# A five-stage decoder pipeline: reordering the work inside each engine's slots, and moving the big weight loads to SyncE

## The edit

In `pass_a`: the order of several calls in the bodies of TensorE, ScalarE, VectorE and GpSimd, with the PSUM turn adapted (`k3` ahead of `q0` and `c`). SyncE issues the big weight loads, after the first `x` and the vectors; ScalarE issues the front weights before it waits for the vectors; the fourth spread of each sequence is issued in the next round, after the loads. No computation is added or removed. A line that is both removed and added was moved.

```diff
@@ -305,7 +305,7 @@
             [sem(f"D{n}_free") for n in range(ND)],
-            [("q0", X_), ("c", S_), ("k3", X_), ("oR", M_),
+            [("k3", X_), ("q0", X_), ("c", S_), ("oR", M_),
              ("q1", X_), ("v1", X_), ("v2", X_), ("v3", X_),
@@ -408,12 +408,13 @@
     def body(f, s, a, b, e):
-        if f is not None:
+        if f is not None and not (isinstance(f, int) and f == 0):
             load_x(f)
...
         if s is not None:
+            spread_v(s, 3)
             spread_v(s, 4)
@@ -425,15 +426,21 @@
         if f is not None:
             store_v(f)
-            for u in range(4):
+            for u in range(3):
                 spread_v(f, u)
+    load_x(0)
     for k, name in vectors:
...
     sp.dma_start(gate[:], w["L0_xattn_gate"].partition_broadcast(P)).then_inc(vectors_in, 16)
+    for tile, name in loads:
+        sp.dma_start(tile[:], w[name].rearrange("(c p) n -> p c n", p=P)).then_inc(loaded, 16)
+    for tile, name in ((gnw, "L0_attn_gn_w"), (gnb, "L0_attn_gn_b")):
+        sp.dma_start(tile[:], w[name].rearrange("h i -> (h i)").partition_broadcast(P)).then_inc(loaded, 16)
+    sp.dma_start(bout[:], w["L0_xattn_b_out"].partition_broadcast(P)).then_inc(loaded, 16)
     rounds(sp, body)
@@ -494,11 +501,11 @@
         if s is not None:
             r_times_k(s)
+        if f is not None:
+            power(0, f)
...
             head_power(a)
-        if f is not None:
-            power(0, f)
@@ -517,22 +524,17 @@
 def _(act):
-    act.wait_ge(vectors_in, N_VECTORS)
-    act.activation(tgate[:], gate[:], ACT.Tanh).then_inc(tanh_gate, 1)
     for tile, name in front_loads:
...
     act.dma_start(wB[:], w["L0_attn_wB"]).then_inc(front_in, 16)
+    act.wait_ge(vectors_in, N_VECTORS)
+    act.activation(tgate[:], gate[:], ACT.Tanh).then_inc(tanh_gate, 1)
     act.wait_ge(const_made, N_CONST)
...
     act.activation(by_head[:], s_bank[0][:, 0:P], ACT.Copy).then_inc(head_made, 1)
-    for tile, name in loads:
-        act.dma_start(tile[:], w[name].rearrange("(c p) n -> p c n", p=P)).then_inc(loaded, 16)
-    for tile, name in ((gnw, "L0_attn_gn_w"), (gnb, "L0_attn_gn_b")):
-        act.dma_start(tile[:], w[name].rearrange("h i -> (h i)").partition_broadcast(P)).then_inc(loaded, 16)
-    act.dma_start(bout[:], w["L0_xattn_b_out"].partition_broadcast(P)).then_inc(loaded, 16)
     def evacuate(use, b, dst, scale=1.0):
@@ -659,17 +661,18 @@
         if b is not None:
             turned_cross(b)
-            queries(b, 0)
         if e is not None:
             turned(e, 6, 0)
+            softmax(e, 7, 0)
+        if b is not None:
+            context_keys(b, 3)
...
         if e is not None:
-            softmax(e, 7, 0)
             turned(e, 6, 1)
...
         if b is not None:
-            context_keys(b, 3)
+            queries(b, 0)
@@ -734,11 +737,12 @@
         if b is not None:
             weights(b, 3)
+        if b is not None:
+            softmax(b, 4, 0)
+            turned(b, 3, 0)
+            softmax(b, 4, 1)
         if a is not None:
             hidden(a, 0)
-        if b is not None:
-            turned(b, 3, 0)
-        if a is not None:
             hidden(a, 1)
@@ -747,8 +751,6 @@
         if b is not None:
             heads_out(b, 1)
-            softmax(b, 4, 0)
-            softmax(b, 4, 1)
@@ -999,18 +1001,18 @@
         if isinstance(a, int) and a == 0:
             fold_gate()
+        if e is not None:
+            head_max(e, 7)
...
             scans(s, 0)
+            read_state(s, 0)
         if e is not None:
-            head_max(e, 7)
+            head_rec(e, 7)
         if s is not None:
             own_token(s)
-            read_state(s, 0)
         if f is not None:
             front_stats(f)
-        if e is not None:
-            head_rec(e, 7)
@@ -1039,6 +1041,8 @@
         if a is not None:
             group_norm(a)
+        if e is not None:
+            last_add(e)
@@ -1047,16 +1051,16 @@
         if b is not None:
             head_max(b, 2)
-        if e is not None:
-            last_add(e)
-            last_stats(e)
+        if f is not None:
+            mixes(f, "w")
...
         if f is not None:
-            mixes(f, "w")
             mixes(f, "v")
+        if e is not None:
+            last_stats(e)
@@ -1069,8 +1073,6 @@
         if s is not None:
             read_state(s, 4)
-        if e is not None:
-            last_norm(e)
@@ -1078,14 +1080,17 @@
         if f is not None:
             mixes(f, "g")
+        if b is not None:
+            head_max(b, 4)
...
             scans(s, 5)
-        if b is not None:
-            head_max(b, 4)
-        if s is not None:
             read_state(s, 5)
             gate_(s)
+        if e is not None:
+            last_norm(e)
+        if f is not None:
+            mixes(f, "k")
@@ -1097,23 +1102,21 @@
         if f is not None:
-            mixes(f, "k")
+            mixes(f, "r")
         if b is not None:
             head_rec(b, 5)
+        if a is not None:
+            ffn_out(a)
...
         if a is not None:
-            ffn_out(a)
+            cross_norm(a)
         if s is not None:
             read_state(s, 7)
-        if f is not None:
-            mixes(f, "r")
-        if a is not None:
-            cross_norm(a)
@@ -1338,20 +1341,19 @@
         if e is not None:
             scores(e, 7)
+            turn_weights(e, 6, 0)
+        if b is not None:
+            context_keys(b, 3)
+        if a is not None:
+            outputs(a, 7)
+        if e is not None:
+            turn_weights(e, 6, 1)
...
         if e is not None:
-            turn_weights(e, 6, 0)
-        if a is not None:
-            outputs(a, 7)
+            weigh(e, 6)
         if s is not None:
             own_token(s)
-        if e is not None:
-            turn_weights(e, 6, 1)
-        if b is not None:
-            context_keys(b, 3)
-        if e is not None:
-            weigh(e, 6)
```

## The computation

```python
# block 1, attn: recurrent attention, 16 heads of 16
h = rms_norm(layernorm(x)); xx = shift(h) - h
r, k, v, g = (h + xx*mu_r) @ Wr, ... ; decay = exp(-exp(w0 + tanh((h + xx*mu_w) @ wA) @ wB))
for t: o_t = r_t . (S + u * k_t v_t);  S = decay_t * S + k_t v_t
o = group_norm(o) * silu(g);  z = h0 + o @ Wo;  x = x + z + gelu(rms_norm(z) @ w1) @ w2
# block 2, xattn: 16 heads of 64, 256 queries, 256 context rows
q = (layernorm(x)*gamma + beta) @ w_q;  k, v = split(ctx @ w_kv)
x = x + (softmax(q k^T / 8) v @ w_out + b_out) * tanh(gate)
# then: quantised FFN, a state-space block, attention over ctx, a quantised linear layer
```

## Baseline

| | |
|---|---|
| median of 3 runs | 2267.19 us (2263.22 to 2270.71) |
| the profiled execution: time, span | 2269.2 us, 2267.5 us |
| granted TensorE clock, mean | 0.918 |
| TensorE matmul (PE) busy | 1869.6 us (82%) |
| VectorE (DVE) busy | 1590.0 us (70%) |
| ScalarE (ACT) busy | 1166.9 us (51%) |
| GpSimd (POOL) busy | 465.7 us (21%) |
| one exponential of a softmax step on ScalarE (L632, 512 of them, four for a pair of heads), mean | 474 ns |

### Its profile

One profiled execution on the slowest core, in us unless ns is written; L12 is line 12 of the kernel. 1 busy time (PEld: TensorE's weight loads), 2 busy tenths in 40 slices (PEclk: granted clock), 3 DMA queues, 4 the chain that ended last, 5 costly groups with the idle time before them and its releaser, 6 DMA issues. The chain is left out here.

```text
span 2267.5 us, 32583 instructions
## 1 busy us (share of the span) xinstructions
PE 1869.6 (82%) x10164; PEld 1330.0 (59%) x10172; DVE 1590.0 (70%) x3107; ACT 1166.9 (51%) x2841; POOL 465.7 (21%) x324
## 2 busy tenths in 40 slices
PE   3468999999999998999999899989884657888885
PEld 2245676676667666766766666766652224555553
DVE  2977685777877677776767878664224876888886
ACT  1114656565665656656565665655663433343442
POOL 0022122121212212121221312111000002433332
PEclk9678999999999999999999999999986878888888
DMA  5322222221222222222222221210002100101100
GB/s 190 100 68 66 57 66 59 59 60 56 69 65 67 53 61 54 64 61 66 67 52 62 58 73 56 57 41 19 5 15 75 47 28 19 42 28 35 34 28 28
DMA packets 72125, 125.31 MB, mean 55 GB/s; under 512 B 5530, under 2 KB 52612, under 8 KB 71812
## 3 DMA queue, kind: packets, MB, share of 16 engines
q1 hardware_dynamic: 67028, 116.46, 18.7%
q10 hardware_dynamic: 5040, 8.13, 1.0%
HBM read 103.60 MB, written 16.78 MB: 53 GB/s over the span
## 5 line engine op out<-in xcount | busy, mean ns | idle before, releaser
L864 DVE TENSOR_TENSOR_SCAN a_state<-a_dT,a_state 128x256 f32<-128x256 f32 x512 | 350.5, 747 | 31.1 <-ACT a_dT L582 24.7
L459 POOL TENSOR_TENSOR a_rstd<-a_var,a_mhalf 128x2 f32<-128x2 f32 x80 | 114.2, 1427 | 942.8 <-DVE a_var L929 551.1
L632 ACT ACTIVATE a_ex<-a_S,a_nmax 128x256 f32<-128x256 f32 x512 | 237.2, 474 | 43.0 <-DVE a_nmax L940 42.8
L641 ACT ACTIVATE a_ex<-a_ex,a_erec 128x256 f32<-128x256 f32 x512 | 217.6, 502 | 76.8 <-DVE a_erec L945 76.8
L651 ACT ACTIVATE a_exT<-a_X 128x512 f32<-128x512 f32 x256 | 152.5, 596 | 167.4 <-PE a_X L1297 166.2
L945 DVE RECIPROCAL a_erec<-a_esum 128x4 f32<-128x4 f32 x128 | 22.3, 174 | 267.1 <-ACT a_ex L632 267.1
L940 DVE TENSOR_REDUCE a_nmax<-a_S 128x2 f32<-128x512 f32 x256 | 162.1, 674 | 53.3 <-PE a_S L1283 53.3
L1283 PE MATMUL a_S<-a_xkT,a_xqT 64*128 64x256 f32 x1024 | 150.1, 413 | 32.3 <-ACT a_ex L632 32.3
L1297 PE MATMUL a_X<-a_ident,a_ex 128*128 128x128 f32 x1024 | 161.3, 282 | 17.4 <-ACT a_exT L651 9.0
L856 DVE TENSOR_TENSOR a_state<-a_state,a_kT 128x1024 f32<-128x1024 f32 x128 | 155.3, 1214 | 21.0 <-ACT a_kT L539 12.2
L875 DVE TENSOR_TENSOR a_rS<-a_state,a_rT 128x1020 f32<-128x1020 f32 x128 | 155.7, 1217 | 4.7 <-PE a_O L1211 3.8
(11 more groups left out here) (296 smaller groups left out, 3620.3 us busy)
## 6 DMA issues: line engine op xcount, KB each, us to landing
a_state<-v_scratch SPq DMA_DIRECT2D x128, 512.0 KB
a_x<-in_x SPq DMA_DIRECT2D x16, 256.0 KB, 6.7
v_scratch<-a_vT SPq DMA_DIRECT2D x16, 256.0 KB, 2.1
a_xm<-in_x SPq DMA_DIRECT2D x16, 256.0 KB, 6.1
a_cx<-in_ctx SPq DMA_DIRECT2D x16, 256.0 KB, 6.2
a_xr<-a_xw SPq DMA_DIRECT2D x16, 256.0 KB, 2.4
x_scratch<-a_x SPq DMA_DIRECT2D x16, 256.0 KB, 6.0
y_scratch<-a_y SPq DMA_DIRECT2D x16, 256.0 KB, 2.2
```

The costliest lines, as they stand in the source:

```text
L632: ins = act.activation(ex[n % 4][:, t, :], s_bank[i][:, t * T:(t + 1) * T], ACT.Exp, bias=nmax[:, n, t:t + 1], accum_out=esum[:, n, t:t + 1])
L641: ins = act.activation(ex[n % 4][:, t, :], ex[n % 4][:, t, :], ACT.Copy, scale=erec[:, n, t:t + 1])
L864: ins = dve.tensor_tensor_scan(state[u % 4][:, k, :], dT[:, u // NJ, :], state[u % 4][:, k, :], 0.0, ALU.mult, ALU.add)
```

## Expected

The prediction took TensorE to set the pace in the full rounds, busy 829 of 900 us. From 2267 us it took 69 for the rounds and 8 for the start, giving 2190 us, range 2168 to 2224.

## Timing with the edit

The edit saved 5.8% of the run time.

The changed kernel takes 2137.35 us (median of 4 runs, 2132.91 to 2139.39), the one before 2268.95 us beside it: a ratio of 0.942, 95% interval 0.939 to 0.945. The profiled execution spans 2137.7 us (2267.5 before) at a mean granted clock of 0.929.

What follows compares the result with a forecast made beforehand.

Steps and rivals of the forecast that it cites:

- TensorE sets the pace, and its four waits go away: Full rounds: waits at the gated turn, scores, queries and key projection shrink, up to 7.0 us a round.
- What comes back: Full rounds: weighing of pair 3 should wait about 1 us, others may open; net gain 5.3 of 7.0 us.
- the term of 5.3 us a round over 13 rounds: Rounds where the reordered stages meet: net gain of 5.3 us each, 69 us in all.
- Some 13 rounds: The number of rounds in which the reordered stages meet, used to multiply the 5.3 us.
- The start: 8 us: Kernel start: without ScalarE's DMA issues the chain starts over 10 us earlier, store and spreads queue; 8 us gained.
- The way to a slower time: Full rounds and start: TensorE waits elsewhere 8 us a round, start gains nothing, about 2280 us; slower chance 0.04.

## Review

### Why the prediction was right in its direction and too small

The main cause of the gain is the order of the calls inside the slots: alone it saves 114.9 of the 131.6 us, and a full round takes 91.7 us (98.2 before) with and without the new start. In the full rounds it works by taking away TensorE's returning waits, and with them the fall of its clock: over twelve rounds 59.9 us less waiting and 23.9 us less lost to the clock, against 82.9 us gained.

The forecast counted 77 us: 5.3 a round over 13 rounds, 69, and 8 for the start. Of the 54.6 us that it missed, some 30 lie in the filling and draining rounds, some 14 in the full rounds (82.9 against 69), and 9.5 in the start.

- **TensorE sets the pace, and its four waits go away.** Right: each of the four waits (3.4, 1.7, 1.5 and 0.4 us a round) is gone from the trace.
- **What comes back.** The forecast named one new wait of about 1 us, at the weighing of pair 3, and took 1.7 us off in all. The weighing of pair 3 waits 0.59 us; with other weighings (up to 0.93 us) the waits left in twelve rounds are 29.4 us, 2.5 us a round. By waits alone a round gains 59.9 / 12 = 5.0 us, near the 5.3 that were counted.
- **The step that failed: the term of 5.3 us a round over 13 rounds, worked out from waits alone.** A full round gained 6.9 us (82.9 / 12), and the fall of the clock behind the waits was put at nothing. Before the change the granted clock fell from 2.4 to 1.2 GHz behind the 3.37 us wait in ten of twelve rounds, and in three behind a wait of 1.7 us; 23.9 us were lost to it in twelve rounds, 2.0 a round, and none after. That the idling is the cause was shown by seven useless matmuls set into the wait: behind it the clock then fell in no round, and the kernel before became 18.4 us faster. The clock of 0.98 that the forecast quoted for 900 us of full rounds, and did not price, was this loss: 0.02 of 900 us is 18 us. Four steps that take 3.3 us after the change took 4.9 us behind the wait (from the first one's start to the last one's end). The Trainium skill, "TensorE: Matmul & The Clock Gate", section "HAM oscillation — how this bites in real kernels", describes a loop whose waits throttle TensorE each time, so that every pass pays for slow matmuls on top of the wait. This trace agrees on the extra price, but not on every pass paying it: ten of twelve did.
- **"Some 13 rounds", and nothing else of the pipeline.** Failed, and by the largest amount: filling and draining rounds count too. The orders alone brought 12.9 us before the first full round and 17 us after the last. In the filling TensorE's waits over 0.25 us fell from 105.1 to 92.8 us with the orders alone, 7.1 us of it where the first norm's turn waits for VectorE; which move did that was not tried. In the three draining rounds the waits fell from 36.8 to 22.3 us, while the clock lost 13.7 us both before and after the change. There TensorE had waited 10.3 us in three waits of up to 4.4 us for the exponentials of pair 4; with only those exponentials put back behind the GELUs, these three waits were back, and the changed kernel became 28.4 us slower (32.1 in the profiled execution, 7.9 of them in these rounds).
- **The start: 8 us.** Under-sized: alone it saved 17.5 us. In the changed kernel the first turned norm came 15.8 us earlier, and store and spreads did queue behind the big loads: the first spread was issued 6.9 us after the store, 2.2 before, and the first recurrence step came 10.5 us earlier. What the forecast left out is the next load: the second sequence's `x` was there 14.3 us earlier (45.0 against 59.4 us). The earlier issue of the spreads gives 11.1 us of this; the other 3.2 came with one spread fewer ahead of the load, which was not tried by itself. VectorE waited for this `x` 3.2 us instead of 7.2.
- **The way to a slower time.** The rival was that TensorE would wait elsewhere for 8 us a round, and the start gain nothing; TensorE waits 2.5 us a round, and the start gained 17.5.

The single moves do not simply add up. Moving VectorE's sum ahead of the scans saved 40.7 us on the kernel before, and taking only that move out of the changed kernel cost 41.8 us, but by different parts: alone, 16 us of waits and 22 of clock in twelve full rounds, and the waits fell by no more because ScalarE's copy of the turned weights then made TensorE wait 1.6 us a round; inside the change, 24 of waits and 15 of clock. About 45 us (131.6 less 41.8, 28.4 and 16.8, the last for the start put back) are left for the moves that were not tried singly, among them the first queries, the feed-forward sum, the mixes and GpSimd's order; what each of them is worth stays open.

### What to carry to other kernels

A wait that returns on the engine that sets the pace is priced by its length plus what its engine does more slowly behind it: compare the durations of the same instructions behind the wait and elsewhere, and read the granted clock in short stretches, not as a mean. When a pipeline's order is changed, price the filling and draining rounds too; the same wait can be longest there. A result that holds a shared bank or buffer should be read out before, not after, a long scan on the engine that reads it.

### What the runs showed of the hardware

- The clock fell behind quite short idling. It fell in ten of twelve rounds behind waits of 3.4 us, in nine of twelve behind waits of 2.0 us (the changed kernel with VectorE's sum moved back behind the scans), and behind waits of 1.7 us in three of twelve (kernel before), five (with the useless matmuls), three (the changed kernel with the exponentials of pair 4 put back) and one (the kernel before with VectorE's sum moved ahead). A fall cost about 1.7 us, 3.4 us at half the clock, so that full rounds of the kernel before, but for the first, take about 96.6, 98.2 or 99.9 us with none, one or two of them; in the changed kernel, where no wait in these rounds is over 0.93 us, every one of the first eleven took 91.7 us.
- Shorter waits can do it where they are close together: in the changed kernel's last draining round the clock fell at 1549 us behind waits of 0.42, 0.78 and 0.69 us within 4 us.
- Matmuls of a zero tile, whose results count for nothing, kept the granted clock at 1.00 behind the 3.4 us wait, in all twelve rounds of the profiled execution.
